# Third attention's end: two weight splits of VectorE behind the norm, and scatters of GpSimd without a wait for it

### What is the reference?

```python
# x: 1024 tokens x 128 per core
q, k, v = (h @ Wq + bq), (h @ Wk + bk), (h @ Wv + bv)      # 8 heads of 16
probs = softmax(einsum('bngh,bmgh->bnmg', q, k) / sqrt(128), axis=-1)   # over the heads
x = layernorm(x + einsum('bnmg,bmgh->bngh', probs, v))

gout = x @ Wgate + bgate
topv, topi = top_k(gout, 2); topw = softmax(topv)
z = (x @ W1[e] + b1[e]) * (x @ W2[e] + b2[e])              # 128 -> 256
g = z @ Wg[e] + bg[e]                                      # 256 -> 256
o = g * sigmoid(g) * (z @ Wl[e] + bl[e])
x = layernorm(x + sum_e combine[e] * (o @ W3[e] + b3[e]))
```

### What was edited?

VectorE's `rest(4)` and `rest(5)`, two subtractions of 128x2048, stood at the end of the second half's attention, the first ahead of the residual of the first two tiles, the second ahead of the residual of the last two. They now stand behind the second half's layer norm. GpSimd no longer waits at the start of `f3` until the second half's x is normed; what it does next there are the scatters of the first half's tiles 2 and 3. GpSimd's `inverse_std` of the second half still comes ahead of them.

```diff
@@ gpsimd @@
         for l in LAYERS:
             s = sems[l]
-            if l not in (LAYERS[0], "f2", "a3"):
+            if l not in (LAYERS[0], "f2", "a3", "f3"):
                 pool.wait_ge(common["x_done"], s["steps before"] * TPI)
...
             if l == "f3":
                 for t in range(2, TPI):
                     sort(0, t)
                 experts3()
                 break
@@ vector, attn3 @@
                 last_probabilities(i)
-                if not more:
-                    rest(4)
                 if more:
                     maximum(i + 1, 0)
                 resid(i, 0)
                 if more:
                     values(i + 1)
                 else:
                     bias_lower()
-                    rest(5)
                 resid(i, 1)
                 dve.wait_ge(*W(s, "resid", i, 2, 4 + 2))
                 layer_norm(s, i, (lambda: maximum(1, 1)) if more else None)
+            for n in (4, 5):
+                rest(n)
```

### What does the profiler show before the change?

How to read it: one execution, slowest core, us unless ns; L and a number is a source line. 1 busy time by engine, 2 the same in 40 slices (tenths; PEclk the granted TensorE clock), 3 DMA queues, 4 the chain that set the end, 5 groups by cost and what they waited for, 6 DMA issues and landing times. The chain is left out here.

```text
span 695.3 us, 11922 instructions; the slowest of 8 cores (679.4 to 695.3 us)
## 1 busy us (share of the span) xinstructions
PE 583.3 (84%) x3878; PEld 439.6 (63%) x3878; DVE 371.7 (53%) x883; ACT 340.1 (49%) x708; POOL 231.7 (33%) x229
## 2 busy tenths in 40 slices
PE   5799988999979998777879999778766899999950
PEld 3566645787856664345448988455444688999840
DVE  5987754414267883225663336397699344333422
ACT  3587767545357775355215766445331044444420
POOL 4055652010010000225053132438777606324023
PEclk9999988999988997999768999979897899999995
DMA  3121150000000000910022311780000201211011
GB/s 70 47 98 46 35 117 1 1 1 0 1 3 2 2 2 2 246 30 1 1 68 58 95 49 41 212 253 1 1 5 9 79 13 40 65 43 39 23 40 38
DMA packets 45946, 32.67 MB, mean 47 GB/s; under 512 B 5889, under 2 KB 43570, under 8 KB 45890
## 3 DMA queue, kind: packets, MB, share of 16 engines
q1 hardware_dynamic: 43842, 27.73, 14.6%
q0 software_dynamic: 2048, 4.20, 2.0%
HBM read 23.26 MB, written 8.52 MB: 46 GB/s over the span
## 5 line engine op out<-in xcount | busy, mean ns | idle before, releaser
L2168 DVE TENSOR_REDUCE neg_max<-banks 128x4 f32<-128x1024 f32 x64 | 78.3, 1223 | 29.2 <-PE banks L1384 21.7
L943 ACT ACTIVATE early<-banks 128x1024 f32<-128x1024 f32 x64 | 64.9, 1013 | 6.0 <-PE banks L1408 5.7
L1372 PE MATMUL banks<-xT,aug 128*128 128x256 f32 x192 | 56.0, 421 | 2.1 <-ACT xT L904 1.2
L731 POOL DMA_INDIRECT sorted<-xres,aw x32 | 35.2, 1100 | 50.8 <-DVE aw L2435 26.4
L693 POOL TENSOR_TENSOR rstd<-mv,epsc 128x4 f32<-128x4 f32 x12 | 2.4, 199 | 125.6 <-DVE mv L2116 125.6
L1372 PEld LDWEIGHTS banks<-xT,aug 128*128 128x128 f32 x192 | 36.1, 208 | 9.2 <-DVE early L2145 1.6
L1552 PE MATMUL banks<-early_r,w_upper 128*128 128x512 f32 x128 | 41.7, 400 | 0.1
L1408 PE MATMUL banks<-q_p,k_p 64*128 64x256 f32 (+1 forms) x256 | 32.3, 332 | 9.7 <-ACT early L943 7.3
L1384 PE MATMUL banks<-k_p,q_p 64*128 64x256 f32 (+1 forms) x256 | 34.2, 345 | 7.2 <-DVE neg_max L2168 6.0
L701 POOL TENSOR_TENSOR rstd<-mv,epsc 128x2 f32<-128x2 f32 x8 | 1.7, 214 | 114.0 <-DVE mv L2197 114.0
L1384 PEld LDWEIGHTS banks<-k_p,q_p 64*128 64x128 f32 (+1 forms) x256 | 20.7, 196 | 29.4 <-issue 14.4
(11 more groups left out here) (286 smaller groups left out, 1530.6 us busy)
## 6 DMA issues: line engine op xcount, KB each, us to landing
early<-in_L_ffn_h_wT SPq DMA_DIRECT2D x8, 256.0 KB, 3.0
early<-in_L_ffn_W SPq DMA_DIRECT2D x2, 1024.0 KB
early<-in_L_ffn_Wg SPq DMA_DIRECT2D x2, 1024.0 KB
early<-in_L_ffn_Wl SPq DMA_DIRECT2D x2, 1024.0 KB
sorted<-max SPq DMA_DIRECT2D x2, 960.0 KB, 8.0
uppers<-sorted SPq DMA_DIRECT2D x6, 320.0 KB, 4.0
result<-wl_place SPq DMA_DIRECT2D x30, 64.0 KB
aug<-sorted SPq DMA_DIRECT2D x6, 320.0 KB, 3.5
```

The source lines that it names most:

```text
L731: pool.indirect_dma_start(sorted3[i][:, :], bass.IndirectOffsetOnAxis(index[:, i, k, t:t + 1], 0), xres[:, i * TPI + t, :], None).then_inc ...
L943: act.activation(pT[g % 2][:, 4 * pair:4 * pair + 4, :], banks[:, 0:2, :].rearrange("p b (k q) -> p (b k) q", k=2), ACT.Exp, scale=float(H ...
L1372: ins = pe.matmul(bk[:, j_ * S:(j_ + 1) * S], aug[:, j_, col, :], xT[:, o:o + S], start=True, stop=True)
L2168: dve.tensor_reduce(neg_max[:, g % 2, :, 2 * pair:2 * pair + 2].rearrange("p q b -> p b q"), banks[:, 2:4, :].rearrange("p b (q n) -> p b ...
```

### How long did it take before?

| what | value |
|---|---|
| time, median of 3 runs (lowest, highest) | 694.23 us (690.53, 694.73) |
| the profiled execution: time, span of its slowest core | 697.17 us, 695.3 us |
| spans of the 8 cores | 679.4 to 695.3 us |
| mean granted TensorE clock, slowest core | 0.917 |
| busy: TensorE, VectorE, ScalarE, GpSimd | 84%, 53%, 49%, 33% |
| the second half's norm: first bn_stats | 538.80 us |
| the second half's norm: four last writes of x (L2121) | from 541.92 us, 1.11 us |
| the last four scatters of the first half (L731) | from 543.32 us; the last from 547.19 us, 0.96 us |
| SyncE's loads of the slots (L640) | issued from 549.51 us |
| the first slot's transpose (L1972) | 553.12 us |

### What happened to the run time?

Change in run time: +0.43%.

The kernel after takes 697.04 us (median of 20 runs), the kernel before in the same comparison 694.48 us. The ratio is 1.0043, with a 95% interval from 1.0024 to 1.0063: slower by 1.7 to 4.4 us. Some executions on this chip are disturbed: they are left out of every ratio here but not of the medians, and the profile of the kernel with the lower parts moved alone, further down, is of one of them. The profiled execution of the kernel after took 697.43 us; its slowest core is core 3, with a span of 695.5 us and a mean granted clock of 0.912.

The account below looks back on a forecast made before the run. The prediction took a cross-engine chain ending in the last layer's first expert slot as the bound, TensorE near its limit afterwards. Of TensorE's 1.25 us some 0.7 should remain: 694.2 - 0.7 = 693.5 us, between 690.5 and 696.0.

Parts of the forecast that it names:

- The residual, the norm and TensorE 1.25 us earlier: Second half, last layer: without the second lower part ahead, the residual starts at about 537.1 instead of 538.35; norm and fillers follow.
- The four scatters could start 2.7 us earlier: GpSimd's last four scatters lose their 1.44 us wait for the norm and could start about 2.7 us earlier, at 540.6.
- Two delays of 1.3 to 2 us use up just those 2.7 us: Lower parts behind the norm delay GpSimd's scatters twice, so the slots' rows land about when they did, within 1 us.
- the strongest way to the other side: Both lower parts hold off the second scatter for 4.6 us; last scatter ends 1.3 us later, first slot about 554: 695.2 us.
- The rows had 0.5 to 1 us of slack: The slots' rows landed roughly 0.5 to 1 us before the first slot, so some 0.7 of TensorE's 1.25 us should remain.

### Why was the prediction wrong?

The forecast was a gain of 0.7 us, 693.5 us. It was slower by 0.43%, about 3 us (697.04 against 694.48 us). The range up to 696.0 us did not hold the time. The chance of 0.95 for a move within 1% was well placed, the direction was not.

**The main cause.** VectorE's two lower parts, moved behind the norm, run back to back for 4.5 us and hold GpSimd's scatter to their end. One scatter takes 4.8 us where it takes 0.96 alone, the slots' rows land late, and the first slot starts 1.2 us later, with TensorE waiting 1.6 to 6.0 us for it. Around that handover TensorE's clock falls to half, on the slowest core to 0.57 and 0.53 in the slots' first 7.7 us, and the time from the first to the last slot's transpose is 104.7 us in place of 102.3. Together that is 3.6 us. With the lower parts moved and GpSimd's wait kept it was as slow or slower (ratio 1.0101, 1.0031 to 1.0172); with the wait taken away and the lower parts left in place it was not slower (0.9981, 0.9952 to 1.0009).

Below, the turning back is TensorE's four transposes ahead of the second half's last residual; times within a core are counted from its start.

**The residual, the norm and TensorE 1.25 us earlier: right.** From the start of the turning back to the first bn_stats of the norm the distance fell from 2.78 to 1.50 us on the average of the eight cores, and from 2.52 to 1.61 between the slowest core before and the slowest after.

**The four scatters could start 2.7 us earlier: right.** Counted from the turning back, the first of them started at 7.04 us before (543.32 - 536.28, core 0) and at 4.50 after (538.41 - 533.91, core 3), 2.5 us earlier; on the average of the cores it was 2.9.

**Two delays of 1.3 to 2 us use up just those 2.7 us, and the rows land when they did: this step failed.** The sum took the low end of its own range: two delays of 1.3 to 2 us are 2.6 to 4 us, and only the low end of that is covered by the 2.7 us gained. It also rested on GpSimd getting its turn between the two lower parts. It did not: the held scatter lost 3.87 us (4.83 - 0.96) in one piece and ended 0.84 us behind the second lower part. The last scatter ended 13.15 us behind the start of the turning back (546.10 + 0.96 - 533.91), where it had been 11.87 (547.19 + 0.96 - 536.28), so 1.3 us later, and 1.0 us later on the average of the cores. With one lower part behind the norm the scatter took 2.63 us, with two 4.8, and with two that it met near their start 5.03: the scatter takes what is left of VectorE's block, and 0.8 to 0.9 us more. The prediction had named this very case, and its 1.3 us, as the strongest way to the other side, and held it to be the less likely. Its 695.2 us for that case was still too low, by what the clock costs below.

The Trainium skill says in "SBUF — State Buffer", in the section "SBUF: two separate sides", that VectorE and GpSimd share one pair of ports as an exclusive lock, that a VectorE operation with two SBUF inputs contends for it with a GpSimd operation that reads SBUF, and that the loser fully blocks. The lower part has two inputs in SBUF, and the scatter reads its row numbers there. By that rule the held scatter ends behind VectorE's block and not at a slower pace beside it; the 4.83, 2.63 and 5.03 us agree. The same page, in "Who interferes with whom", tells of a `tensor_tensor` on VectorE that did not stall a DMA; here a `tensor_tensor` did hold the scatter, and the measurement decides. Which of the scatter's accesses was blocked no run shows.

**The rows had 0.5 to 1 us of slack: wrong for some cores.** It was read off the slowest core alone. On cores 2 and 3 of the kernel before, the first slot already waited 0.43 and 0.62 us for the rows. There an earlier norm could give nothing, and a later landing counted in full.

**What had no term at all: the clock behind the wait.** The sum took a late first slot as a shift, one for one. It costs more. In the kernel before, with eight of its filler matmuls (their results nobody reads) taken out and nothing else changed, TensorE waited 1.25 to 2.37 us for the rows, and the slots lasted 104.7 us in place of 102.3; the ratio was 1.0044 (1.0012 to 1.0076). In the changed kernel with 12 fillers more the slots lasted 102.2 or 102.3 us on the six cores where the wait had shrunk to 0.68 us or less, although the scatter was held as long; its time, with a ratio of 1.0043, could not be told from that of the change. The loss goes with how long the clock stays low and not with the length of the wait: of the changed kernel's cores, one waited 2.42 us and had the clock at 0.50 for 10 us, and its slots last 105.7 us; another waited 2.24 us and had 1.00, 0.58, 0.74 and 1.00 in the same 10 us, and its slots last 103.5. So by the traces 2.4 of the 3.6 us came from the clock, twice the part that was argued about. The trace before could have raised the question: filler matmuls right up to the first slot on six of the eight cores, and a granted clock of 1.00 behind them.

The Trainium skill, in "TensorE: Matmul & The Clock Gate", section "What's actually happening", calls 1.2 GHz the clock of an engine that has been idle and 2.4 GHz that of a busy one. The trace agrees: on the slowest core of the changed kernel the granted clock is 0.57 and 0.53 in the 7.7 us behind the wait, close to 0.5 of 2.4 GHz, and 1.00 later on.

### What carries over to other kernels?

Before a large two-input VectorE operation on SBUF is moved off one path, look at what GpSimd does in the new place: here a scatter was held to the end of the whole VectorE block, and two operations back to back counted as one block. When a chain hands over to TensorE, count a late handover twice: once for the wait, and once for the slow start behind it (1.2 to 3.4 us on the cores of the changed kernel, 2.4 on average, for waits of 1.6 to 6.0 us). And compare distances within each core, on all cores: one had the slack, its neighbour did not.

### What did the runs show of the hardware that was not expected?

Fillers are a fixed number of matmuls, not a fixed time. The 20 ahead of the turning of x take 7.73 us when they begin at the low clock, as on core 3 of the changed kernel, and 4.84 us at the high one, as on its core 4. The wait for the norm in front of them was the same, 0.84 and 0.85 us, and changed nothing: on core 3 the clock was at 0.50 ahead of it and behind it, on core 4 at 1.00. Core 4, the stretch of that wait and then the timeline:

```profile
526.30:527.10 0.80, 0.00 (x0) 0.00 (x0) 0.74 (x3) 0.00 (x0) 0.71 (x1) 1.00 0.24 82
```

```profile
527.14 4.84 PE L1342 MATMUL banks<-ones_r 128*128 128x512 f32 x20 [0.85 <-DVE stats L2112]
...
534.05 4.35 PE L1342 MATMUL banks<-ones_r 128*128 128x512 f32 x18
...
544.38 0.48 PE L1972 MATMUL banks<-ident,aug 128*128 128x128 f32 x1 [5.98 <-DMA aug<-sorted]
```

So a faster TensorE ahead of the handover runs out of fillers sooner, 12.8 us behind the start of the turning back against 16.1 on core 3, waits longer for the rows (5.98 us against 1.60; the rows also landed 1.0 us later there), and meets the low clock in the slots all the same.
